# Memory pass in blocks of sixteen time steps, with merged head weights

## The chip, the cores and the metric

The kernel runs on one core of a Trainium2 chip. The metric is the device time of one execution in microseconds, taken as the median of the runs; the profile is of one execution and has its own time. PE is TensorE, PEld its weight loads, DVE VectorE, ACT ScalarE, POOL GpSimd, SP the engine that issues most transfers.

## What is computed

An audio tower with two layers: frames and mel features, an attention with integer softmax, an attention with a routed mixture of experts, then the part that matters here, a memory layer, and a second routed mixture. The memory layer, cut to its core (`x` has 32 rows of 250 time steps of 192 numbers; 8 heads of 64):

```python
q = (x @ w_query.T).reshape(B, S, NH, DK)
k0, v0, g0 = k[0], v[0], sigmoid(x @ w_gate.T)[0]      # of batch row 0 alone
def step(fw, inp):
    q_t, k0_t, v0_t, g0_t = inp
    retrieved = einsum('bhk,hkv->bhv', q_t, fw)
    write = (0.1 * g0_t)[:, None, None] * (k0_t[:, :, None] * v0_t[:, None, :])
    return 0.95 * fw + write, retrieved
return x + retrieved @ w_out.T
```

What is read at step t is so a sum over the earlier steps s of batch row 0 with the weight 0.95^(t-1-s), the same keys and values for all 32 rows.

## The kernel before

The kernel is a sequence of passes, each a block with programs for the five engines that meet at its end. `memory_pass` (L2312 to L2668) follows the first layer's experts and precedes `route_one_pass`. A row is 250 time steps, held as 125 partitions by 2.

Stage A of a row: SP loads its slots, weights and `hx` (L2404 to L2406); GpSimd gathers four sets of expert outputs of 125 rows (L2576); VectorE adds them up (L2624), takes mean and variance (`norm_stats`, L195 to L201), GpSimd the inverse root (`inverse_root`, L189), VectorE normalises (`norm_apply`, L208) to `xl` and writes the sum `hs` (L2639). TensorE turns `xl` (`turn_tokens`, L329), ScalarE copies it to `xT` (L2545), TensorE projects the queries (L2431) and ScalarE copies them to `qT` (L2538).

Stage B: for each of 8 heads TensorE multiplies the keys of row 0 with the row's queries (L2465, L2467), VectorE weighs the 125x375 scores with the table of decays (L2611), and TensorE multiplies them with `vo`, the values of row 0 already taken through the output weights and the gate (L2475). All heads add up in one PSUM tile.

Stage C: VectorE adds `hs` (L2649) to give `h4` and takes the second norm, giving `x5`; TensorE turns it (L329), ScalarE copies it (L2551), TensorE projects the switch (`project_tokens`, L336 and L338), ScalarE copies the logits (L2554); SP stores `h4`, `x5` and the logits (L2410, L2413, L2416).

Row 0 also gives keys, values, gate and `vo` once (`remember`: L2431, L2446, L2453 on TensorE, L2529 and L2533 on ScalarE, L2595 to L2603 on VectorE).

The order is written out by hand: every engine runs `rows_deep(engine, step, depth)`, in which one step handles stage A of a row, stage B of the row before and stage C of the one before that, interleaved head by head. The first and last steps are written out, the middle is a loop in code over pairs of rows.

```python
def lag(b1, b2, h, n):
    row, head = (b1, h - n) if h >= n else (b2, MEM_HEADS + h - n)
    return [(row, head)] if row is not None else []
```

`audio_tower` declares the tensors in HBM and `layouts` the weights' layouts; `constants` holds the decay table.

## Time and profile before

| | |
|---|---|
| median of 3 runs | 5281.08 us (5267.37 to 5285.28) |
| profiled execution, its own time | 5279.68 us |
| its span, first to last instruction | 5277.9 us |
| busy: PE, PEld | 3835.9 us (73%), 2782.2 us (53%) |
| busy: DVE, ACT, POOL | 2762.2 us (52%), 1873.5 us (35%), 668.5 us (13%) |
| mean granted clock of TensorE | 0.762 |

The busy shares are means over a dozen passes with different limits, so the pass that is changed has to be read by itself: windows of the span, groups by line within a window, and the timeline. A row of the timeline has the start, the length, the engine, the line, the operation with what it writes and reads, the number of merged instructions, and in brackets how long the engine had been idle and what ended that. A matmul in f32 shows as two records, a transpose as one. The granted clock is a share of 2.4 GHz.

### The profile page before, as it was taken

How to read it: one execution, taken by the hardware profiler on the slowest of the kernel's cores; microseconds unless marked ns; L12 is line 12 of the kernel's file. 1: busy time of each engine (PE TensorE's matmuls, PEld its weight loads, DVE VectorE, ACT ScalarE, POOL GpSimd, SP SyncE). 2: the span in 40 equal slices, each digit the busy share in tenths (PEclk: the TensorE clock that was granted, in tenths of full speed). 3: DMA queues.
4: the chain of work that ended last, by engine and by line, in shares of the span. 5: the costliest groups of instructions: out<-in, count | busy, mean ns of one | idle time of the engine just before them, and what ended most of it. 6: DMA issues, size and time to landing. Idle time of an engine off the chain costs nothing. (4 is left out here: it accounts for less than half of the span.)

```text
span 5277.9 us, 83418 instructions
## 1 busy us (share of the span) xinstructions
PE 3835.9 (73%) x24679; PEld 2782.2 (53%) x24680; DVE 2762.2 (52%) x5780; ACT 1873.5 (35%) x3654; POOL 668.5 (13%) x666
## 2 busy tenths in 40 slices
PE   3997888858888527999980089997899994009950
PEld 2665655523333224666650079997788883008950
DVE  3666888879999755666641012221444445402222
ACT  0111222258888623555540045554111110004520
POOL 1000000000000000011103610000232230140014
PEclk9997555555555557999985589999899997559975
DMA  3111111111111121222214311112111112121124
GB/s 123 46 44 35 36 35 34 33 28 31 31 31 32 34 79 58 71 68 68 68 54 124 86 53 50 50 50 58 34 47 45 46 48 91 17 73 50 50 81 133
DMA packets 315524, 293.67 MB, mean 56 GB/s; under 512 B 148157, under 2 KB 285065, under 8 KB 313930
## 3 DMA queue, kind: packets, MB, share of 16 engines
q1 hardware_dynamic: 272714, 236.53, 15.4%
q0 software_dynamic: 36864, 37.31, 2.7%
q10 hardware_dynamic: 5888, 19.12, 1.0%
q8 instruction: 28, 0.46, 0.0%
q14 instruction: 30, 0.25, 0.0%
HBM read 156.73 MB, written 135.33 MB: 55 GB/s over the span
## 5 line engine op out<-in xcount | busy, mean ns | idle before, releaser
L2301 DVE COPY experts_w1s<-weights_w 128x1158 f32 x202 | 154.6, 765 | 619.6 <-ACT experts_gT L2271 416.7
L2234 PE MATMUL experts_ps_o<-weights_w,experts_gT 128*128 x2424 | 447.6, 335 | 0.0
L2271 ACT ACTIVATE experts_gT<-experts_ps_h,experts_w1s 128x128 f32<-128x128 f32 x1212 | 334.3, 375 | 286.0 <-PE experts_ps_h L2225 286.0
L2264 ACT ACTIVATE experts_xT<-experts_ps_x,weights_gb 128x128 f32<-128x128 f32 x404 | 162.8, 453 | 742.9 <-PE experts_ps_x L2211 742.9
L2210 PE MATMUL experts_ps_x<-kept_ident,experts_x 128*128 128x128 f32 x202 | 55.9, 277 | 492.5 <-DMA experts_x<-slotted 490.4
L2234 PEld LDWEIGHTS experts_ps_o<-weights_w,experts_gT 128*128 128x128 f32 x2424 | 388.4, 190 | 24.4
L2306 DVE TENSOR_TENSOR experts_out<-experts_ps_o,weights_b 128x192 f32<-128x192 f32 x202 | 72.3, 358 | 544.5 <-PE experts_ps_o L2234 544.5
L1890 DVE TENSOR_REDUCE fattn_top<-fattn_ps_s 125x4 f32<-125x1000 f32 x192 | 230.4, 1200 | 200.2 <-PE fattn_ps_s L1617 199.9
L2475 PE MATMUL mem_ps_o<-mem_vo,mem_sT 125*125 125x192 f32 x1536 | 314.8, 341 | 0.0
L2221 PE MATMUL experts_ps_h<-experts_xT,experts_w1s 128*128 128x128 f32 x2424 | 306.2, 276 | 0.0
L2611 DVE TENSOR_TENSOR mem_sT<-mem_ps_s,mem_decay 125x375 f32<-125x375 f32 x256 | 140.1, 547 | 290.6 <-PE mem_ps_s L2467 278.8
L2210 PEld LDWEIGHTS experts_ps_x<-kept_ident,experts_x 128*128 128x128 f32 x202 | 28.7, 142 | 495.3 <-issue 492.3
L2221 PEld LDWEIGHTS experts_ps_h<-experts_xT,experts_w1s 128*128 128x128 f32 x2424 | 289.2, 193 | 0.0
L2285 POOL DMA_INDIRECT slotted<-experts_rows_x,experts_slots x192 | 228.5, 1190 | 408.6 <-DMA experts_slots<-slots 293.2
L869 DVE TENSOR_REDUCE quant_row_max<-quant_ps_s 125x4 f32<-125x1000 f32 x192 | 229.4, 1195 | 71.9 <-PE quant_ps_s L795 71.9
L1783 ACT ACTIVATE fattn_pT<-fattn_ps_t 125x1000 f32<-125x1000 f32 x192 | 192.7, 1004 | 195.5 <-PE fattn_ps_t L1625 195.4
L2475 PEld LDWEIGHTS mem_ps_o<-mem_vo,mem_sT 125*125 125x125 f32 x1536 | 244.9, 187 | 27.9
L1230 DVE SCALAR_TENSOR_TENSOR isoft_e<-isoft_sq,kept_par,isoft_pw 125x1000 f32<-125x1000 f32 x192 | 240.9, 1255 | 12.4 <-DVE isoft_acc L1254 10.3
L1063 PE MATMUL isoft_ps_oT<-isoft_e,isoft_vf 125*32 125x250 f32 x1536 | 181.8, 624 | 84.9 <-DVE isoft_e L1230 82.8
L1118 ACT ACTIVATE isoft_kn<-isoft_k,kept_par 125x1000 int16<-125x1000 int16 x192 | 216.8, 1129 | 74.9 <-DVE isoft_k L1213 74.9
L1617 PE MATMUL fattn_ps_s<-fattn_kT,fattn_qT 32*125 32x250 f32 x1536 | 219.9, 404 | 14.2 <-DVE fattn_top L1890 7.2
L870 DVE TENSOR_REDUCE quant_least<-quant_ps_s 125x1 f32<-125x1000 f32 x192 | 228.7, 1191 | 0.0
(379 smaller groups left out, 8254.6 us busy)
## 6 DMA issues: line engine op xcount, KB each, us to landing
experts_x<-slotted SPq DMA_DIRECT2D x202, 96.0 KB, 1.9
slot_out<-experts_out SPq DMA_DIRECT2D x202, 96.0 KB, 1.6
slotted<-tok_zeros ACTq DMA_DIRECT2D x12, 1056.0 KB, 15.2
qk<-quant_qk SPq DMA_DIRECT2D x32, 375.0 KB
isoft_qk<-qk SPq DMA_DIRECT2D x32, 375.0 KB
hxl<-fattn_ax SPq DMA_DIRECT2D x32, 375.0 KB
fattn_cx<-hxl SPq DMA_DIRECT2D x32, 375.0 KB
weights_w<-in_w SPq DMA_DIRECT2D x16, 579.0 KB, 12.3
```

The lines of the kernel that those rows point to most:

```text
L869: ch.of(nc.vector.tensor_reduce(row_max[0:TR, r.u, 4 * p:4 * p + 4], s_, AX.X, ALU.max))
L870: nc.vector.tensor_reduce(least[0:TR, p:p + 1], s_, AX.XYZ, ALU.min).then_inc(pair_done, 1)
L1118: nc.scalar.activation(kn[0:TR, p % 2], k[0:TR, p % 2], ACT.Copy, scale=par(keep, "n_step", TR)).then_inc(kn_done, 1)
L1230: nc.vector.scalar_tensor_tensor(e_[0:TR, slot(r, p)], sq[0:TR, p % 2], par(keep, "c_rest", TR), pw[0:TR, slot(r, p)].bitcast(BF16), ALU.a ...
L1617: last = nc.tensor.matmul(ps_s[0:TR, e, i, 0:S], qT[at:at + HPB, r.u, g, i * TR:i * TR + TR], kT[at:at + HPB, r.u, g, :], start=True, stop ...
L1783: nc.scalar.activation(pT[0:TR, p], ps_t[0:TR, :, :, 0:S], ACT.Exp).then_inc(p_done, 1)
L1890: nc.vector.tensor_reduce(top[0:TR, r.u, :, 2 * (p % 2):2 * (p % 2) + 2, p // 2].rearrange("p t h -> p h t"), ps_s[0:TR, :, :, 0:S], AX.X, ...
L2221: nc.tensor.matmul(ps_h[:, r.u, i % 2, at:at + SLOTS], w1s[:, r.u, i * 128:i * 128 + 128], xT[:, r.u, 0, :], start=(i < 2), stop=False, sk ...
L2234: last = nc.tensor.matmul(ps_o[:, r.u, 0:D], gT[:, r.u, i, :], w2[:, bass.ds(e, 1), i, :].squeeze(1), start=(i == 0), stop=(i == HC - 1))
L2271: last = nc.scalar.activation(gT[:, r.u, i, :], ps_h[:, r.u, i % 2, at:at + SLOTS], ACT.Gelu, bias=w1s[:, r.u, W1_BIAS + i:W1_BIAS + i + 1])
L2285: nc.gpsimd.indirect_dma_start(io["slotted"], bass.IndirectOffsetOnAxis(ap=slots[0:TR, r.u, at:at + 1], axis=0), rows_x[0:TR, r.u, t, :], ...
L2475: last = nc.tensor.matmul(ps_o[0:TR, t, 0:D], sT[0:TR, h % 4, i * TR:i * TR + TR], vo[0:TR, j, h, :], start=(h == 0 and j == 0), stop=(h = ...
```

## The change

The pass works in blocks of 16 time steps and batches of 8 rows. Row 0's keys are taken through the query weights as its values are through the output weights (`past_kq`, `past_vo`), so that queries aren't projected: `xl`, turned, meets the merged keys directly. Both are stored to HBM and read back with a partition for each of 16 times and 8 heads, 16 blocks in all. A state per block, 192 by 192, sums up all earlier blocks: `advance` makes 15 of them in a row, once. A tile of 128 is 8 rows by 16 time steps; for each of the 64 tiles `recall_scores` gives the scores within the block, `weigh` masks them, `recall` adds the state's part and the block's part, ScalarE copies the result, SP stores it to `past_y` in HBM, and `load_y` reads it back row by row for stage C.

All engines run the same 48 steps, fully written out. Step n has stage A of row n (n under 32), two tiles (n from 8 to 39: the batch before), and stage C of row n - 16. Steps 1 to 7 have the set-up as well: row 0's keys and values in 1, the merged parts in 2 and 3, the stores in 3, the loads back in 4, the turned keys in 5, the states in 6 and 7. Stage A keeps its operations, with three gather buffers; GpSimd issues two of a row's gathers before the first inverse root and two after it. The diff, cut; helpers that are not shown (`load`, `read_x`, `stage_a`, `apply_a`, `gates`, `value_part`, VectorE's `advance`) have the operations of those before, on the new tiles:

```diff
+        BLOCK, BATCH = 16, 8
+        BLOCKS = (S + BLOCK - 1) // BLOCK
+        LAST = S - (BLOCKS - 1) * BLOCK
+        TILES = B // BATCH * BLOCKS
+        PER_STEP = BLOCKS // BATCH
...
+        yr = c.sb("yr", [128, 2, 2, D])
...
+        STEPS = B + 2 * BATCH
+        PARTS, TURNS, SCAN = (2, 3), 5, (6, 7)
+        HALF_PARTS = MEM_HEADS // len(PARTS)
+        def row_a(n):
+            return n if n < B else None
+        def row_c(n):
+            return n - 2 * BATCH if n >= 2 * BATCH else None
+        def tiles(n):
+            return range((n - BATCH) * PER_STEP, (n - BATCH + 1) * PER_STEP) if BATCH <= n < B + BATCH else ()
+        def scan(n):
+            if n not in SCAN:
+                return ()
+            return range(0, 7) if n == SCAN[0] else range(7, BLOCKS - 1)
...
+            def load_y(b):
+                group = b // BATCH
+                for s in range(4):
+                    sp.wait_ge(y_out[s], 16 * (group + 1) * BLOCKS // 4)
+                wait(sp, h4_done, b - 1)
+                sp.dma_start(yr[0:TR, b % 2], io["past_y"][b, 0:S].rearrange("(t p) d -> p t d", t=2)).then_inc(yr_in[b % 2], 16)
+            for b in range(3):
+                load(b)
             for tile, name in loads:
                 sp.dma_start(tile[:], io[name]).then_inc(loaded, 16)
+            sp.wait_ge(inited, 3)
+            for name in ("past_vo", "past_kq"):
+                sp.dma_start(io[name][8 * S:8 * BLOCK * BLOCKS], zeros[:]).then_inc(padded, 16)
+            for n in range(STEPS):
+                if n + 3 < B:
+                    load(n + 3)
+                if n == PARTS[-1]:
+                    for tile, name, done, stored_ in ((vo, "past_vo", v_done, v_stored), (kq, "past_kq", k_done, k_stored)):
+                        sp.wait_ge(done, 1 + MEM_HEADS)
+                        for t in range(2):
+                            sp.dma_start(io[name][t * 8 * TR:(t + 1) * 8 * TR].rearrange("(p h) d -> p h d", h=MEM_HEADS),
+                                         tile[0:TR, t]).then_inc(stored_, 16)
+                if n == PARTS[-1] + 1:
+                    sp.wait_ge(padded, 32)
+                    sp.wait_ge(k_stored, 32)
+                    sp.dma_start(keysT, io["past_kq"].rearrange("(i p) d -> p i d", p=128)).then_inc(keysT_in, 16)
+                    sp.wait_ge(v_stored, 32)
+                    sp.dma_start(values_, io["past_vo"].rearrange("(i p) d -> p i d", p=128)).then_inc(values_in, 16)
+                for k in tiles(n):
+                    g, i = k // BLOCKS, k % BLOCKS
+                    sp.wait_ge(y_ready, k + 1)
+                    sp.dma_start(io["past_y"][g * BATCH:(g + 1) * BATCH, i * BLOCK:(i + 1) * BLOCK, :], y[:, k % 4])\
+                        .then_inc(y_out[k % 4], 16)
+                if n + 1 < STEPS and row_c(n + 1) is not None:
+                    load_y(row_c(n + 1))
+                if row_c(n) is not None:
+                    b = row_c(n)
+                    sp.wait_ge(h4_done, b + 1)
+                    sp.dma_start(io["h4"][b], h4[0:TR, b % 2]).then_inc(stored[b % 2], 16)
+                    sp.wait_ge(x5_ready, b + 1)
+                    sp.dma_start(io["x5"][b], x5[0:TR, b % 2]).then_inc(stored[b % 2], 16)
+                    sp.wait_ge(logits_done, b + 1)
+                    sp.dma_start(io["logits"][b], logits[0:TR, b % 2]).then_inc(stored[b % 2], 16)
...
+            def key_and_value_parts(n):
+                j, m = n % 2, n // 2
+                for source, w, ps, ps_sem, done in ((kT, wq, ps_m, k_ps, k_done), (vT, wout, ps_y, v_ps, v_done)):
+                    pe.wait_ge(done, n + 1)
...
+                pe.wait_ge(k_done, 1 + MEM_HEADS)
+                pe.wait_ge(keysT_in, 16)
+                for k in range(BLOCKS // 2):
+                    wait(pe, keys_ready, k - 1)
+                    for half in range(2):
+                        for i in range(2):
+                            at = (2 * half + i) * 128
+                            last = nc.tensor.transpose(ps_m[0:DH, k % 2, at:at + 128],
+                                                       keysT[:, 2 * k + i, half * DH:half * DH + DH], keep["ident"][:])
+                    last.then_inc(keys_ps, 1)
...
+            def advance(i):
...
+                wait(pe, state_ready, i - 1)
+                for half in range(2):
+                    last = nc.tensor.matmul(ps_m[0:DH, i % 2, half * D:half * D + D], keysT[:, i, half * DH:half * DH + DH],
+                                            values_[:, i, :], start=True, stop=True)
+                last.then_inc(state_ps, 1)
+            def recall_scores(k):
+                g, i = k // BLOCKS, k % BLOCKS
+                if i == 0:
+                    pe.wait_ge(xT_ready, (g + 1) * BATCH)
+                wait(pe, sm_ready, k - 1)
+                for half in range(2):
+                    last = nc.tensor.matmul(ps_s[:, k % 2, 0:128], keys[:, half, i, :], xT[:, g % 2, half, i, :],
+                                            start=(half == 0), stop=(half == 1))
+                last.then_inc(scores_ps, 1)
+            def recall(k):
+                g, i = k // BLOCKS, k % BLOCKS
+                if k == 0:
+                    pe.wait_ge(v_done, 1 + MEM_HEADS)
+                wait(pe, y_ready, k - 1)
+                if i > 0:
+                    if g == 0:
+                        pe.wait_ge(state_ready, i)
+                    for half in range(2):
+                        nc.tensor.matmul(ps_y[:, k % 2, 0:D], xT[:, g % 2, half, i, :], state[:, i, half, :],
+                                         start=(half == 0), stop=False)
+                pe.wait_ge(sm_ready, k + 1)
+                nc.tensor.matmul(ps_y[:, k % 2, 0:D], sm[:, k % 2, :], values_[:, i, :], start=(i == 0), stop=True)\
+                    .then_inc(y_ps, 1)
+            for n in range(STEPS):
+                if n == 1:
+                    first_keys_and_values()
+                if n in PARTS:
+                    at = PARTS.index(n) * HALF_PARTS
+                    for part in range(at, at + HALF_PARTS):
+                        key_and_value_parts(part)
+                if n == TURNS:
+                    turn_keys()
+                for i in scan(n):
+                    advance(i)
+                for k in tiles(n):
+                    recall_scores(k)
+                for k in tiles(n):
+                    recall(k)
+                if row_a(n) is not None:
+                    pe.wait_ge(xl_ready, n + 1)
+                    wait(pe, xT_ready, n)
+                    turn_tokens(nc, ps_x, xl[:, n % 2], ident).then_inc(xT_ps, 1)
+                if row_c(n) is not None:
+                    b = row_c(n)
+                    pe.wait_ge(x5_ready, b + 1)
+                    wait(pe, logits_done, b)
+                    pe.wait_ge(gate_exp, 1)
+                    turn_tokens(nc, ps_c, x5[:, b % 2], ident).then_inc(x5T_ps, 1)
+                    pe.wait_ge(x5T_ready, b + 1)
+                    project_tokens(nc, ps_c, wswitch, x5T, EXPERTS).then_inc(logits_ps, 1)
...
+                for k in tiles(n):
+                    act.wait_ge(y_ps, k + 1)
+                    wait(act, y_out[k % 4], k // 4 * 16)
+                    nc.scalar.activation(y[:, k % 4], ps_y[:, k % 2, 0:D], ACT.Copy, scale=of_row).then_inc(y_ready, 1)
...
+            def gather(b, choices):
+                if choices[0] == 0:
...
+                for i in choices:
+                    nc.gpsimd.indirect_dma_start(gathered[0:TR, b % 3, i, :], None, io["slot_out"],
+                                                 bass.IndirectOffsetOnAxis(ap=slots[0:TR, b % 4, i:i + 1], axis=0))\
+                        .then_inc(outputs_in[b % 3], 16)
+            gather(0, range(4))
+            gather(1, range(4))
+            for n in range(STEPS):
+                if n + 2 < B:
+                    gather(n + 2, (0, 1))
+                if row_a(n) is not None:
+                    inverse_root(nc, pool, ln1, n)
+                if n + 2 < B:
+                    gather(n + 2, (2, 3))
+                if row_c(n) is not None:
+                    inverse_root(nc, pool, ln2, row_c(n))
...
+            def weigh(k):
+                dve.wait_ge(scores_ps, k + 1)
+                wait(dve, y_ps, k - 1)
+                nc.vector.tensor_tensor(sm[:, k % 2].rearrange("p (b s) -> p b s", b=BATCH),
+                                        ps_s[:, k % 2, 0:128].rearrange("p (b s) -> p b s", b=BATCH),
+                                        mask.unsqueeze(1).to_broadcast([128, BATCH, BLOCK]), ALU.mult).then_inc(sm_ready, 1)
+            def stage_c(b):
+                chc.start(b * c_count)
+                dve.wait_ge(yr_in[b % 2], 16 * (b // 2 + 1))
+                dve.wait_ge(chain_a, (b + 1) * a_count)
+                wait(dve, stored[b % 2], b // 2 * 48)
+                nc.vector.tensor_tensor(h4[0:TR, b % 2], yr[0:TR, b % 2], hs[0:TR, b % HOLD], ALU.add).then_inc(h4_done, 1)
+                dve.wait_ge(h4_done, b + 1)
+                norm_stats(nc, dve, chc, h4[:, b % 2], ln2)
...
+            for n in range(STEPS):
+                if row_a(n) is not None:
+                    stage_a(n)
+                if n == 1:
+                    gates()
+                if n in PARTS:
+                    at = PARTS.index(n) * HALF_PARTS
+                    for part in range(at, at + HALF_PARTS):
+                        value_part(part)
+                if n == SCAN[0]:
+                    dve.wait_ge(keys_ps, BLOCKS // 2)
+                    nc.vector.tensor_scalar(keysT, keysT, to_next, None, ALU.mult).then_inc(scaled, 1)
+                for i in scan(n):
+                    advance(i)
+                for k in tiles(n):
+                    weigh(k)
+                if row_c(n) is not None:
+                    stage_c(row_c(n))
+                if row_a(n) is not None:
+                    apply_a(n)
+                if row_c(n) is not None:
+                    b = row_c(n)
+                    norm_apply(nc, dve, h4[:, b % 2], x5[:, b % 2], ln2, b).then_inc(x5_ready, 1)
...
+        ("past_vo", [MEM_HEADS * 256, D], F32), ("past_kq", [MEM_HEADS * 256, D], F32), ("past_y", [B, 256, D], F32),
...
-        "wq_1": halves(x["L1_attn_w_query"].T)[0:DH],
+        "wq_1": x["L1_attn_w_query"].reshape(MEM // 128, 128, D).transpose(1, 0, 2),
```

## Rows read from the trace of the kernel before

**Rows 1.** Windows: us, busy PE, PEld, DVE, ACT, POOL, granted clock, DMA share, GB/s
```profile
3671.80:4411.10 739.30, 696.55 (x3656) 580.46 (x3656) 323.54 (x915) 84.31 (x166) 203.73 (x195) 0.96 0.17 45
...
3780.00:4360.00 580.00, 580.00 (x3093) 487.00 (x3092) 272.34 (x771) 70.13 (x139) 176.78 (x167) 1.00 0.18 47
...
5150.00:5250.00 100.00, 0.00 (x0) 0.00 (x0) 25.50 (x69) 0.00 (x0) 43.10 (x36) 0.50 0.45 136
...
550.00:600.00 50.00, 44.80 (x146) 29.94 (x145) 43.15 (x53) 10.78 (x12) 0.00 (x0) 0.50 0.12 37
...
3700.00:3750.00 50.00, 38.39 (x153) 28.11 (x151) 13.27 (x37) 5.94 (x10) 7.97 (x7) 0.69 0.08 18
```

**Rows 2.** Groups by line, 3780 to 4360 us: busy, mean ns, idle before
```profile
L2475 PE MATMUL mem_ps_o<-mem_vo,mem_sT 125*125 125x192 f32 x1326 | 271.3, 341 | 0.0
...
L2431 PE MATMUL mem_ps_q<-mem_xT,mem_wq 96*128 96x250 f32 x445 | 106.0, 380 | 0.0
...
L2576 POOL DMA_INDIRECT mem_gathered<-slot_out,mem_slots x112 | 138.0, 1232 | 52.7 <-issue 35.3 <-DMA mem_hx<-hx 17.4
```

**Rows 3.** Timeline: the logits copy of two neighbouring rows, and the last store
```profile
4005.40 0.18 ACT L2554 ACTIVATE mem_logits<-mem_ps_c 125x16 f32<-125x16 f32 x1 [2.25 <-PE mem_ps_c L338]
...
4026.41 0.18 ACT L2554 ACTIVATE mem_logits<-mem_ps_c 125x16 f32<-125x16 f32 x1 [2.25 <-PE mem_ps_c L338]
...
4410.85 0.26 SPq L2416 DMA_DIRECT2D logits<-mem_logits  x1
```

**Rows 4.** Timeline: a gather, and row 0's stage A
```profile
3687.07 1.21 POOL L2576 DMA_INDIRECT mem_gathered<-slot_out,mem_slots  x1 [0.30 <-issue]
...
3692.66 0.74 DVE L2624 SCALAR_TENSOR_TENSOR mem_h<-mem_gathered,mem_weights,mem_hx 125x192 f32<-125x192 f32 x2 [24.66 <-DMA mem_gathered<-slot_out,mem_slots]
...
3695.58 0.17 DVE L201 TENSOR_SCALAR mem_n_ve<-mem_n_mv 125x2 f32<-125x2 f32 x1
...
3695.84 0.72 POOL L189 TENSOR_TENSOR mem_n_rstd<-mem_n_ve,mem_n_half 125x2 f32<-125x2 f32 x1 [6.04 <-DVE mem_n_ve L201]
...
3697.40 0.56 DVE L2639 TENSOR_TENSOR mem_hs<-mem_h,mem_xl 125x384 f32<-125x384 f32 x1
```

**Rows 5.** Timeline: TensorE early in the pass and at its end
```profile
3697.51 1.04 PE L329 MATMUL mem_ps_x<-kept_ident,mem_xl 125*96 125x125 f32 x4 [30.47 <-DVE mem_xl L208]
...
3739.11 1.96 PE L2475 MATMUL mem_ps_o<-mem_vo,mem_sT 125*125 125x192 f32 x6
...
4402.23 2.19 PE L2475 MATMUL mem_ps_o<-mem_vo,mem_sT 125*125 125x192 f32 x12
```

**Rows 6.** Timeline: row 0's keys, gate and two of its value parts
```profile
3699.22 5.60 PE L2431 MATMUL mem_ps_s<-mem_xT,mem_wk 96*128 96x250 f32 x16 [0.67 <-ACT mem_xT L2545]
...
3712.04 0.18 ACT L2533 ACTIVATE mem_gate<-mem_ps_s 125x16 f32<-125x16 f32 x1
...
3714.49 1.01 PE L2453 MATMUL mem_ps_s<-mem_wout,mem_vT 64*125 64x192 f32 x4 [0.92 <-DVE mem_vo L2603]
...
3716.34 1.00 PE L2453 MATMUL mem_ps_s<-mem_wout,mem_vT 64*125 64x192 f32 x4 [0.84 <-DVE mem_vo L2603]
```

**Rows 7.** Transfers: one of hx, who awaited it, two DMA-view rows
```profile
4028.67 0.26 SPq L2406 DMA_DIRECT2D mem_hx<-hx  x1
...
4033.22 1.28 POOL L2576 DMA_INDIRECT mem_gathered<-slot_out,mem_slots  x1 [1.09 <-DMA mem_hx<-hx]
...
experts_x<-slotted SPq DMA_DIRECT2D x202, 96.0 KB, 1.9
...
q8 instruction: 5, 0.08, 0.1%
```

**Rows 8.** Timeline: stage C of the last row
```profile
4404.46 0.56 DVE L2649 TENSOR_TENSOR mem_h<-mem_ps_o,mem_hs 125x384 f32<-125x384 f32 x1 [3.45 <-PE mem_ps_o L2475]
...
4408.53 0.58 ACT L2551 ACTIVATE mem_x5T<-mem_ps_c 96x500 f32<-96x500 f32 x1 [5.88 <-PE mem_ps_c L329]
...
4410.57 0.18 ACT L2554 ACTIVATE mem_logits<-mem_ps_c 125x16 f32<-125x16 f32 x1 [1.47 <-PE mem_ps_c L338]
```

432 lines of the change are left out of this document (182 added, 250 removed).

## Prediction

> **What bounds the kernel now.** I read the windows of the span first. The memory pass lasts from its first weight load at 3671.8 us to its last store at 4411.1, 739.3 us of the 5277.9, and it is the only pass the diff touches: every other pass keeps its instructions, so the whole answer is how long the new pass takes. In its middle TensorE is busy for 580.00 of 580 us at a granted clock of 1.00, VectorE for 272 us, GpSimd for 177 [rows 1]. The groups by line show where that goes: the value matmuls of L2475 alone hold TensorE 271 us of the 580, the query projections of L2431 another 106 [rows 2]. Two logits copies a row apart, in order of time, give the period, 4026.41 - 4005.40 = 21.0 us, and the last one the end [rows 3]. TensorE binds, and nothing else is near it.
>
> **What the change removes.** Per row: eight projections, sixteen score and twenty-four value matmuls on TensorE, eight 125x375 weighings on VectorE, two query copies on ScalarE. What stays per row is the gather, two norms, two turns and the switch projection. Per step come two tiles (four score and six recall matmuls, two weighings, two copies). The 32 rows run through 48 steps instead of 34, eight with only stage A, eight with A and tiles, sixteen with all, eight with tiles and C, eight with C.
>
> **Durations.** GpSimd issues a gather each 1.21 + 0.30 = 1.52 us; stage A on VectorE runs from 3692.66 to 3695.75 = 3.1 us; the inverse root takes 0.72, with its waits 0.85; the apply plus sum ends 1.3 us after its start [rows 4]. TensorE needs two prices. Six records of 192 columns took 1.96 us at 3739 and twelve took 2.19 at 4402; four turns took 1.04 us early in the pass [rows 5]. These are the 1.2 and 2.4 GHz levels: 0.33 and 0.18 us a record of 192 columns, and I scale the 128-column records to 0.25 and 0.12. A step with everything has twelve recall records, eight score records, eight turns and eight switch records: at the low level 3.9 + 2.0 + 2.1 + 1.9 = 9.9 us, at the high one 2.2 + 1.0 + 1.2 + 1.3 = 5.7, plus 0.85 for the x5T copy it waits for and some semaphores: **10.9 or 6.6 us**.
>
> **Set-up, steps 0 to 7.** (a) To the first row's xl: 25.6 us now; the row loads go ahead of the weights, so 22. (b) From there to row 1's xl, because VectorE waits for the gates first: projections begin at 3699.22, gate exponent at 3712.04 [rows 6]; with two more copies 18. (c) Eight parts in steps 2 and 3: now one part per 1.85 us (3714.49 to 3716.34) [rows 6]; with the key part between, 2.1; with stage A and apply 22.5 for both steps. VectorE stands behind each part, and stage A, GpSimd's root and TensorE's turn behind VectorE. (d) The round trip through HBM: four stores of 750 KB, then keys of 1536 KB are read back (values follow under the next term). Low end: 136 GB/s, what the output pass sustains with rows of the same 125 partitions [rows 1], 22.6 us for the stores; high end: sixteen serial transfers like hx, 187.5 KB in 4.5 us (issued 4028.67, awaited at 4033.22) [rows 7], 73 us. SP issues all four without waits, so nearer the low end: 28, and 11 for the keys (ends 11 and 16 x 1.9 = 30 us [rows 7]): 39. SP stands in these waits, with the loads of row 8 on behind it; rows up to 7 are already asked for. (e) Eight groups of four key turns at 1.05, the scaling of 3072 columns about 3 (at most 4.5, eight times the 0.56 us that 384 columns took [rows 4]), fifteen state advances at 4 x 0.33 = 1.3, the steps' own stage A, apply and turn: 36.5. Each wait here is on the path, since steps 5 to 7 queue on TensorE behind the turns, and VectorE behind the advances. Sum **138 us** (112 to 170).
>
> **Steps 8 to 15.** GpSimd binds: four gathers 6.1 + one root 0.95 = 7.05; TensorE at the low level about 6.9 beside it. 7.2 x 8 = **57.6**.
>
> **Steps 16 to 31.** A chain closes on itself: stage A 3.1, root with its waits 1.05, two gathers 3.0, second root 0.85, x5 apply 0.85: 8.9 us, if TensorE is at the high level. At the low level TensorE itself needs 10.9. The sum depends on the clock. A stretch where TensorE is busy 44.8 of 50 us but in pieces stands at 0.50; this pass's own set-up, busy 38.4 of 50, at 0.69 [rows 1]. The second is the nearest, same tiles and engine, so I take the middle, 9.9 x 16 = **158.4**. SP issues nine transfers a step, each about 0.4 us apart [rows 7]; the yr load, behind the y stores, lands in about 4.5 us, just within the step. Weighings (two of at most the 0.56 us that 384 columns take [rows 4]) and y copies I cost at nothing: VectorE waits for the second root meanwhile and ScalarE is nearly idle; with that cover gone they would add about 1 us a step.
>
> The Trainium skill, "TensorE: Matmul & The Clock Gate", Part 1 (the HAM clock gate) and its section on HAM oscillation, says that dense work releases the half rate and that waits between bursts bring it back, burst by burst. That speaks against this change, which leaves TensorE idle between bursts: by it every step would rise and fall again, between the two ends, as taken. By the 0.50 row alone every step would stay low, 10.9, and the sum would be 25 us more.
>
> **Steps 32 to 39.** Scores, weighing 0.3, stage C 2.05, root 0.95, apply 0.7, turn, copy, projection in series: 10.3 low, 8.0 high, taken 9.2 x 8 = **73.6**. **Steps 40 to 47.** Stage C to logits takes 6.3 us (4404.46 to 4410.75) [rows 8]; the load of yr two rows on is issued only behind these logits on SP and takes 0.8 + 4.5, so two rows take about 12.4: 6.2 x 8 = **49.6** (low end 5.5 each). **Rest.** Four group borders where the y store must land before SP loads yr, 1.9 us each less some slack: 6. Last row's end, more semaphores to clear: 5 (bounds 3 and 9).
>
> **Sum.** 138 + 57.6 + 158.4 + 73.6 + 49.6 + 6 + 5 = 488 us against 739.3, 251 less. The profiled execution took 5279.68, so 5029; it lies 1.4 us under the median of the runs, well inside their spread of 18.
>
> **Rivals.** *Clock high throughout*: GpSimd and VectorE set the steps. Steps 16 to 31 lose 16 us, 32 to 39 10, the last 6, the set-up 15: 4982. For it: a dense run of matmuls in each step, and GpSimd and VectorE then set an even beat; against: the 0.50 row, where a busier TensorE stayed low.
>
> *Clock low and HBM slow*: 10.9 and 10.3 add 25 us, 30 more for the round trip, 5 at the borders: 5089. For it: the 0.50 row; and four 187.5 KB transfers a step, where the pass moved 45 GB/s in all [rows 1].
>
> *Not pipelined after all*: if each step's yr load had to follow that step's own recall, a step would be 10.9 + 1.9 + 0.8 + 4.5 = 18.1 in 24 steps: 5029 + 24 x 8.25 = 5227. Against it: SP loads yr one step ahead of stage C.
>
> *Slower than before, by instruction loading*: now the row loop is code that repeats and the pass drew only 5 packets on one instruction queue [rows 7]; after, all 48 steps are written out on five engines. If each step waited for code on its chain, it decides from 251 / 48 = 5.2 us a step on; two waits of 3.2 us, between the 1.9 and 4.5 us of other loads [rows 7], in each step would be 307 us: 5336. Against it: the first steps of the pass, written out already, wait for named engines [rows 6].
>
> **Chances.** Forecast 0.50, clock high 0.20, clock low and HBM slow 0.25, not pipelined 0.02, slower by code 0.03. A measurement tells about 0.3%, 16 us, from no change. Only the last two cases, or their milder halves, come near zero: faster 0.96, same 0.01, slower 0.03. The range, 4965 to 5100, takes in the first three cases, with the set-up's ends (112 to 170) laid about them, and leaves out the last two and the far corners, under 2 in 10.
>
> **What would show it.** In the new profile: steps 16 to 31 should come 8.9 to 10.9 us apart by their logits copies, VectorE's x5 apply waiting for GpSimd or TensorE full; a gap on TensorE ahead of the key turns, ended by the load of the keys, of some 35 us after the last part; first tile near 138 us after the pass begins; a granted clock between 0.5 and 1.0 in the tile steps; GpSimd about 250 us busy or issuing. I am wrong if the set-up is over 170 us, if a step takes more than 11.5 us, if SP's issue is what steps wait for, or if idle time with no releaser stands ahead of instructions throughout.

## The result and the profile after

The changed kernel took 5001.65 us (median of 4 runs, 4994.47 to 5010.30), the kernel before 5283.18 (4 runs): a ratio of 0.9473, with a 95% interval of 0.9446 to 0.9500. The profiled execution took 4995.77, its span 4993.9. The time is inside the predicted range, and 27 us under the forecast of 5029.

The first view is the timeline of the changed kernel (start, duration, engine, line, output and input, and in brackets the idle time ahead of it and what ended that). These rows are where one stretch of the pass ends and the next begins:

```profile
3660.20 0.30 SPq L2442 DMA_DIRECT2D mem_slots<-slots  x1
...
3681.51 0.67 DVE L208 TENSOR_SCALAR mem_xl<-mem_h,mem_n_mv,mem_n_rstd 125x192 f32<-125x192 f32 x2 [0.84 <-POOL mem_n_rstd L189]
...
3697.09 0.67 DVE L208 TENSOR_SCALAR mem_xl<-mem_h,mem_n_mv,mem_n_rstd 125x192 f32<-125x192 f32 x2
...
3717.84 0.81 DVE L208 TENSOR_SCALAR mem_xl<-mem_h,mem_n_mv,mem_n_rstd 125x192 f32<-125x192 f32 x2
...
3717.95 0.64 SPq L2467 DMA_DIRECT2D past_vo<-mem_vo  x2
...
3745.22 0.40 SPq L2472 DMA_DIRECT2D mem_kq<-past_kq  x1
...
3752.88 5.01 PE L2538 MATMUL mem_ps_m<-kept_ident,mem_kq 128*96 128x128 f32 x24 [27.98 <-DMA mem_kq<-past_kq]
...
3761.52 5.47 PE L2550 MATMUL mem_ps_m<-mem_vo,mem_kq 128*96 128x192 f32 x28 [1.88 <-DMA mem_vo<-past_vo]
...
3779.43 1.16 PE L2561 MATMUL mem_ps_s<-mem_xT,mem_keys 96*128 96x128 f32 x8 [0.73 <-ACT mem_xT L2623]
...
3832.65 2.08 PE L2561 MATMUL mem_ps_s<-mem_xT,mem_keys 96*128 96x128 f32 x8 [0.73 <-ACT mem_xT L2623]
...
3995.97 1.14 PE L2561 MATMUL mem_ps_s<-mem_xT,mem_keys 96*128 96x128 f32 x8
...
4071.15 0.18 ACT L2664 ACTIVATE mem_logits<-mem_ps_c 125x16 f32<-125x16 f32 x1 [2.00 <-PE mem_ps_c L338]
...
4123.14 0.18 ACT L2664 ACTIVATE mem_logits<-mem_ps_c 125x16 f32<-125x16 f32 x1 [2.00 <-DMA x<-mem_x]
...
4123.35 0.26 SPq L2489 DMA_DIRECT2D logits<-mem_logits  x1
...
4128.85 0.29 SPq L2841 DMA_DIRECT2D route_logits<-logits  x1
```

The reader can lay the prediction's terms against the differences between these starts:

| term | predicted, us | measured, us |
|---|---|---|
| a, to row 0's xl | 22 | 21.3 |
| b, to row 1's xl | 18 | 15.6 |
| c, parts, to row 3's xl | 22.5 | 20.8 |
| d, HBM round trip, to the key turns | 39 | 35.0 |
| e, turns and states, to the first scores | 36.5 | 26.6 |
| set-up | 138 | 119.2 |
| steps 8 to 15 | 57.6 | 53.2 |
| steps 16 to 31 | 158.4 | 163.3 |
| steps 32 to 39 | 73.6 | 75.2 |
| steps 40 to 47 | 49.6 | 52.0 |
| the borders, inside the measured steps | 6 | |
| first load to last logits copy | 483 | 463 |

From the last logits store to the next pass's first load are 5.5 us; before they were 4.3 (that load began at 4415.11, the store is in [rows 3]). The rest lies outside: the pass begins at 3660.2 instead of 3671.8 [rows 1], behind code that is the same. In the twelve runs below it begins between 3655.8 and 3672.6, so I count that as scatter between executions, and judge the prediction by the pass: 463 us for 483.

The windows over these stretches (us, busy PE, PEld, DVE, ACT, POOL with counts, granted clock, DMA share, GB/s) answer to [rows 1]:

```profile
3753.00:3779.40 26.40, 19.12 (x104) 14.30 (x104) 18.07 (x42) 6.38 (x14) 15.29 (x14) 0.92 0.49 123
3779.00:3832.00 53.00, 39.46 (x188) 34.08 (x188) 33.94 (x114) 11.64 (x33) 41.84 (x39) 0.74 0.44 110
3832.00:3996.00 164.00, 121.63 (x569) 107.76 (x569) 102.69 (x351) 36.27 (x97) 97.57 (x89) 0.69 0.43 125
3996.00:4071.00 75.00, 55.89 (x254) 50.47 (x253) 22.48 (x80) 12.85 (x32) 5.51 (x8) 0.68 0.28 84
4071.00:4123.00 52.00, 23.34 (x97) 19.16 (x96) 18.10 (x64) 6.12 (x16) 5.50 (x8) 0.50 0.31 97
```

TensorE, full before, is busy for 74% of steps 16 to 31, GpSimd for 59%, VectorE for 63%: in the mean nothing is full, so waits set the step. The logits copies of rows 3 to 6 show that steps are uneven (8.1, 12.9 and 8.4 us apart):

```profile
3875.83 0.18 ACT L2664 ACTIVATE mem_logits<-mem_ps_c 125x16 f32<-125x16 f32 x1 [2.00 <-PE mem_ps_c L338]
...
3883.93 0.18 ACT L2664 ACTIVATE mem_logits<-mem_ps_c 125x16 f32<-125x16 f32 x1 [1.19 <-PE mem_ps_c L338]
...
3896.81 0.18 ACT L2664 ACTIVATE mem_logits<-mem_ps_c 125x16 f32<-125x16 f32 x1 [2.00 <-PE mem_ps_c L338]
...
3905.18 0.18 ACT L2664 ACTIVATE mem_logits<-mem_ps_c 125x16 f32<-125x16 f32 x1 [1.19 <-PE mem_ps_c L338]
```

Inside the long step the timeline shows a chain of late work, from a gather that waits for its row's hx to the turn of x5:

```profile
3876.03 0.26 SPq L2489 DMA_DIRECT2D logits<-mem_logits  x1
...
3877.43 0.71 SPq L2444 DMA_DIRECT2D mem_hx<-hx  x1
...
3883.69 1.14 PE L2561 MATMUL mem_ps_s<-mem_xT,mem_keys 96*128 96x128 f32 x8
...
3884.81 1.28 POOL L2680 DMA_INDIRECT mem_gathered<-slot_out,mem_slots  x1 [4.25 <-issue]
...
3887.22 0.56 DVE L2769 TENSOR_TENSOR mem_h<-mem_yr,mem_hs 125x384 f32<-125x384 f32 x1 [2.06 <-DMA mem_yr<-past_y]
...
3887.64 0.73 POOL L189 TENSOR_TENSOR mem_n_rstd<-mem_n_ve,mem_n_half 125x2 f32<-125x2 f32 x1
...
3888.94 0.99 DVE L208 TENSOR_SCALAR mem_xl<-mem_h,mem_n_mv,mem_n_rstd 125x192 f32<-125x192 f32 x2
...
3889.98 0.83 PE L329 MATMUL mem_ps_x<-kept_ident,mem_xl 125*96 125x125 f32 x4 [3.20 <-DVE mem_xl L208]
...
3891.64 0.73 POOL L189 TENSOR_TENSOR mem_n_rstd<-mem_n_ve,mem_n_half 125x2 f32<-125x2 f32 x1
...
3892.40 0.67 DVE L208 TENSOR_SCALAR mem_x<-mem_h,mem_n_mv,mem_n_rstd 125x192 f32<-125x192 f32 x2 [1.88 <-POOL mem_n_rstd L189]
...
3893.12 1.07 PE L329 MATMUL mem_ps_c<-kept_ident,mem_x 125*96 125x125 f32 x4 [2.31 <-DVE mem_x L208]
...
3896.57 2.05 PE L2561 MATMUL mem_ps_s<-mem_xT,mem_keys 96*128 96x128 f32 x8
```

GpSimd stood 4.25 us before the first gather (the row gives no releaser but the issue; the view of hx below has it); the first root queues behind two gathers (3887.64), VectorE waited 2.06 us for yr, TensorE 3.20 us for xl, the second root queues behind two further gathers (3891.64), and TensorE waits 2.31 us for x5. Then eight score records take 2.05 us instead of 1.14: the clock has fallen in the waits. The views of the tiles hx (3780 to 4010 us) and yr (the whole pass) name the two transfers, in us and times:

```profile
  POOL mem_gathered L2680: 27.9, 9
```

```profile
  DVE mem_h L2769: 50.1, 19
```

All nine waits for hx lie in steps 16 to 31. Of those for yr only seven do, 14.5 us; 10.0 us lie in steps 32 to 39 and 25.6 in the last eight.

Why hx comes late can be read from the first two rows of the long step: SP issues the next row's loads only behind the logits store of the step before, and that store stands in SP's program until ScalarE has copied the logits (3875.83). The hx load then went out at 3877.43, and GpSimd waited for it until 3884.81, 7.4 us later. In steps 16 to 31 (3832 to 3996) SP stood for the logits copies 31.5 us in 14 times:

```profile
SPq L2489 <- ACT mem_logits L2664: 31.5, 14, 3.6
```

### The profile page after: what moved, and what is told of

The parts are those of the page before. It is cut to its first block and busy times, and to the rows that moved or that the text cites. A ratio compares the mean times of both kernels' runs of the same rounds, so it can differ in the third digit from the quotient of the medians.

```text
span 4993.9 us, 76866 instructions
## 1 busy us (share of the span) xinstructions
PE 3417.4 (68%) x22355; PEld 2442.5 (49%) x22356; DVE 2662.9 (53%) x5608; ACT 1874.4 (38%) x3711; POOL 673.4 (13%) x665
## 5 line engine op out<-in xcount | busy, mean ns | idle before, releaser
L1230 DVE SCALAR_TENSOR_TENSOR isoft_e<-isoft_sq,kept_par,isoft_pw 125x1000 f32<-125x1000 f32 x192 | 240.8, 1254 | 12.4 <-DVE isoft_acc L1254 10.3
L345 PE MATMUL quant_ps_qk<-quant_xnT,kept_wqkv 96*128 96x250 f32 x384 | 209.8, 649 | 18.4 <-DMA quant_xnT<-xnT 15.3
L1123 ACT ACTIVATE isoft_sq<-isoft_rem,kept_par 125x1000 f32<-125x1000 int16 x192 | 215.8, 1124 | 3.3 <-DVE isoft_rem L1224 3.3
L1625 PE MATMUL fattn_ps_t<-fattn_qT,fattn_kT 32*125 32x250 f32 x1536 | 215.7, 398 | 1.2 <-ACT fattn_pT L1783 1.0
## 6 DMA issues: line engine op xcount, KB each, us to landing
weights_w<-in_w SPq DMA_DIRECT2D x16, 579.0 KB, 12.2
```

Source lines behind the costliest of these rows:

```text
L1123: nc.scalar.activation(sq[0:TR, p % 2], rem[0:TR, p % 2], ACT.Square, bias=par(keep, "b_half", TR)).then_inc(sq_ready, 1)
L1230: nc.vector.scalar_tensor_tensor(e_[0:TR, slot(r, p)], sq[0:TR, p % 2], par(keep, "c_rest", TR), pw[0:TR, slot(r, p)].bitcast(BF16), ALU.a ...
L1625: last = nc.tensor.matmul(ps_t[0:TR, e, i, 0:S], kT[at:at + HPB, r.u, g, i * TR:i * TR + TR], qT[at:at + HPB, r.u, g, :], start=True, stop ...
```

## The experiments

The question is what sets steps 16 to 31: the prediction's mix of GpSimd's loop and TensorE's clock, late loads of hx and yr, or a loop through TensorE's own queue. Two runs go at the set-up. Of each run: mean us a step, from the copies of xT (rows 8 to 15) and of the logits (rows 0 to 15, 15 to 23, 23 to 31); the pass from its first load to its last logits copy, all from one profiled execution; the ratio to the kernel before with its interval, from four runs of the change and five of each other kernel. e4 leaves steps 16 to 47 as they are and has 10.03, 9.23 and 6.80 us there, so a few tenths in the columns 32-39 and 40-47 tell nothing.

| run | 8-15 | 16-31 | 32-39 | 40-47 | pass | ratio |
|---|---|---|---|---|---|---|
| the change | 6.62 | 10.03 | 9.37 | 6.50 | 462.9 | 0.9473 (0.9446-0.9500) |
| e1_rows_early | 6.62 | 9.73 | 8.85 | 6.76 | 460.2 | 0.9475 (0.9460-0.9489) |
| e2_yr_early | 6.62 | 9.86 | 7.57 | 6.26 | 443.3 | 0.9444 (0.9431-0.9458) |
| e3_filler | 6.65 | 9.92 | 9.12 | 6.87 | 464.6 | 0.9471 (0.9455-0.9486) |
| e4_stores_early | 6.65 | 10.03 | 9.23 | 6.80 | 456.9 | 0.9464 (0.9451-0.9477) |
| e5_both_loads | 6.66 | 8.77 | 7.64 | 6.16 | 432.1 | 0.9422 (0.9407-0.9437) |
| e6_lag | 6.62 | 8.95 | 6.69 | 5.84 | 425.2 | 0.9426 (0.9413-0.9440) |
| e7_loads_and_lag | 6.64 | 8.37 | 6.21 | 5.44 | 415.0 | 0.9383 (0.9367-0.9398) |
| e8_loads_lag_fill | 6.58 | 8.56 | 5.69 | 5.76 | 416.2 | 0.9386 (0.9370-0.9401) |
| e9_three_gathers | 5.97 | 9.80 | 8.81 | 6.57 | 452.6 | 0.9442 (0.9429-0.9455) |
| e10_shift_c | 6.66 | 8.08 | 5.53 | 5.20 | 410.0 | 0.9381 (0.9368-0.9393) |
| e11_setup | 6.65 | 8.45 | 5.61 | 5.81 | 405.1 | 0.9356 (0.9343-0.9369) |
| e12_all | 6.71 | 8.08 | 5.86 | 5.13 | 399.0 | 0.9345 (0.9323-0.9368) |

**Row loads earlier (e1).**

```diff
-        hx = c.sb("hx", [128, 4, 2, D])
+        hx = c.sb("hx", [128, 6, 2, D])
...
-                if n + 3 < B:
-                    load(n + 3)
+                if n + 5 < B:
+                    load(n + 5)
```

> Slots, weights and hx get six buffers instead of four, so that a row's loads are issued two steps earlier; nothing else changes. In the changed kernel GpSimd waited nine times, 27.9 us in all, for a row's hx load before it could issue that row's gathers, and the inverse roots stand behind the gathers on its queue. Theory 'late rows' (the long steps of 16 to 31 are long because hx lands late, which the prediction did not count): these waits go, steps 16 to 31 fall from 10.0 us to 8.5 to 9.0, the pass gets 15 to 25 us shorter (463 to some 443), ratio to the kernel before 0.943. Theory 'loop and clock' (the prediction: VectorE's and GpSimd's loop 8.9 us at the full clock, TensorE 10.9 at half): only a wait is moved, GpSimd waits for VectorE's statistics or TensorE fills up instead, the steps stay at 9.7 to 10.1, ratio 0.946 to 0.948.

The hx view of this run names nobody who waited. Yet the step fell by 0.3 us alone, and by step and ratio this run came out as the prediction's own theory said; only e5 below shows otherwise. The waits of 3844 to 4004 us (who, for what, us, times, longest) show where the rest went:

```profile
POOL mem_n_rstd L189 <- DVE mem_n_ve L201: 43.5, 31, 4.4
...
DVE mem_h L2771 <- DMA mem_yr<-past_y: 23.2, 10, 4.9
```

In the change the same two were 19.3 and 14.5 us (3832 to 3996). The next wait took the place of the one removed, and the two rows' loads that now come in the set-up moved the first scores from 119.2 to 123.2 us after the pass's begin.

**yr earlier (e2).**

```diff
-        yr = c.sb("yr", [128, 2, 2, D])
+        yr = c.sb("yr", [128, 3, 2, D])
...
-                if n + 1 < STEPS and row_c(n + 1) is not None:
-                    load_y(row_c(n + 1))
+                for ahead in (1, 2):
+                    b = row_c(n + ahead)
+                    if b is not None and b < B and (b % BATCH == 0) == (ahead == 1):
+                        load_y(b)
```

> yr gets three buffers and is loaded two steps ahead of its stage C, except for the first row of each group of eight, whose y is stored only one step ahead. VectorE waited 50.1 us in 19 times for yr. Theory 'late yr' (the prediction costed the yr load as just within the step): most of these waits go; steps 16 to 31 fall by about 0.9 us each (14.6 us of waits in 16 steps), steps 40 to 47, which come 5.5 and 6.9 us apart in turn, all fall to about 5.5, so that the pass is 15 to 25 us shorter, ratio 0.943. Theory 'loop and clock': in steps 16 to 31 the next wait takes their place and only the last eight gain, 5 us or less, ratio 0.946 to 0.948.

The size is as the theory of the late yr said, 19.6 us, the place is not: steps 32 to 39 gave 14 of them, steps 16 to 31 only 0.2 us each where 0.9 was expected. Copies of the logits there now come 6.9 us apart, five times in a row:

```profile
4035.18 0.18 ACT L2666 ACTIVATE mem_logits<-mem_ps_c 125x16 f32<-125x16 f32 x1 [1.19 <-PE mem_ps_c L338]
...
4042.09 0.18 ACT L2666 ACTIVATE mem_logits<-mem_ps_c 125x16 f32<-125x16 f32 x1 [1.19 <-PE mem_ps_c L338]
```

**TensorE filled (e3).**

```diff
+            def fill(n, count):
+                for _ in range(count if n >= 2 * BATCH else 0):
+                    nc.tensor.transpose(ps_m[:, 0, 0:128], keep["ident"][:], keep["ident"][:])
...
+                    fill(n, 3)
                     pe.wait_ge(xl_ready, n + 1)
```

> In steps 16 and later TensorE gets eight more transposes of the identity, whose result nothing reads: three ahead of its wait for xl, three ahead of its wait for x5, two ahead of its wait for x5T. This tests the half clock as the cause of the long steps. Theory 'clock' (the prediction: 10.9 us where TensorE is at half rate, 8.9 where it isn't): the waits are filled, the granted clock in steps 16 to 31 rises from about 0.70 to over 0.9, two score records no longer take 0.33 us and over but 0.19, and the steps fall to about 9.0 us, the pass some 15 to 25 us shorter. Theory 'late transfers': the clock may rise, but the long steps stay where the loads of hx and yr are late, steps 9.7 to 10.2 us; at most 5 us gained, or up to 10 us lost by the added records in steps that did not wait.

```profile
3852.00:4003.00 151.00, 116.25 (x651) 106.19 (x650) 96.68 (x330) 33.37 (x89) 92.29 (x85) 0.79 0.45 132
```

The clock rose to 0.79, not to over 0.9, the step fell by 0.1 us, and the ratio is that of the change. By the prediction's own scale (10.9 us at 0.5, 8.9 at 1.0) a rise by 0.10 would be worth 0.4 us, less the time of the eight added records. So the clock was moved only a part of the way, and the run alone does not settle its share.

**Both loads (e5); TensorE's turns a step later (e6); both (e7); both and filled (e8).** The edit of e6, on TensorE (ScalarE follows, SP stores the logits a step later):

```diff
             for n in range(STEPS):
+                if n > 0 and row_a(n - 1) is not None:
+                    pe.wait_ge(xl_ready, n)
+                    turn_tokens(nc, ps_x, xl[:, (n - 1) % 2], ident).then_inc(xT_ps, 1)
...
-                if row_c(n) is not None:
-                    b = row_c(n)
+                if row_c(n - 1) is not None:
+                    b = row_c(n - 1)
                     pe.wait_ge(x5_ready, b + 1)
```

> The row loads two steps earlier (as in the first experiment) and the yr loads one step earlier (as in the second), together; alone the first took steps 16 to 31 from 10.03 to 9.73 us and the second to 9.86, with another wait growing each time. Theory 'late transfers' (each loses to the other, so that only both together free the step): steps 16 to 31 fall to 8.5 to 9.0 us, the pass from 463 to some 425, ratio 0.940. Theory 'TensorE's order' (a loop closes through TensorE's own queue: x5 apply 0.7, its turn, the x5T copy, the logits, the next step's scores, the weighing, stage C 2.0, the second root 1.0; by the rows of the changed kernel some 7.9 us at the full clock and 10.0 at half): steps 16 to 31 stay at 9.4 to 9.8, the pass gets to some 440, ratio 0.944.

> TensorE turns xl and x5 one step later than before: xl of the step before ahead of the tiles, x5 of the step before and its logits behind the tiles; h4, x5 and logits get a third buffer, the pass has a 49th step. The loads are as in the change. This takes TensorE's waits for xl and x5 out of a step (18 and some 17 us in steps 16 to 31) and opens the loop from x5 through TensorE's queue back to stage C. Theory 'TensorE's order': steps 16 to 31 fall from 10.0 to 8.5 to 9.2 us, steps 32 to 39 from 9.4 to 7 to 8.5, the pass is 15 to 30 us shorter, ratio 0.942 to 0.944. Theory 'late transfers': the loads' waits stay and the steps with them, 9.7 to 10.2, less than 8 us gained, ratio 0.946 to 0.948.

> The earlier loads and TensorE's later turns together. If both make the step, neither is left: what remains is GpSimd's four gathers and two roots, about 7.6 us with their gaps, VectorE's own work of some 6.5 us, or TensorE's records, 7.4 us as they ran in the change: steps 16 to 31 at 7.6 to 8.4 us, steps 32 to 39 at 6 to 7, the pass at 400 to 420, ratio 0.936 to 0.939. If something else sets the step (the transfer engines' share of 0.44 for the four transfers of 187.5 KB and the y stores, or TensorE's half clock), it stays above 9 us and the pass above 430.

> As the one before, with eight more transposes of the identity per step from step 16 on, whose result nothing reads (four at the step's start, four ahead of the wait for x5T). In the earlier filler run the granted clock of steps 16 to 31 rose from 0.69 to 0.79 and the step fell by 0.1 us. Theory 'clock' (with the other waits gone TensorE's records set the step): the clock rises again and the step falls by over 0.4 us against the one before. Theory 'GpSimd and the transfers': no gain, the step the same within 0.2 us, or longer by the fillers' own time, 8 records of 0.15 to 0.3 us.

e5's step, 8.77 us, is inside the range of the late transfers; its pass and its ratio are between the two theories. The loads bring 0.3 and 0.2 us alone and 1.3 together. GpSimd's work is the same in e5 and the granted clock 0.72 (3847 to 3991 us), so the step is under the 8.9 us for which the prediction's loop needed the full clock. By the prediction's scale the rise from 0.69 to 0.72 would account for 0.1 of the 1.3 us.

e6, with the loads of the change, takes off 1.1 us, as the theory of TensorE's order said (steps 32 to 39 fell further than it said, to 6.69). But the edit moves two things. TensorE's wait for xl fell from 18.2 to 4.3 us (3829 to 3976, against 3832 to 3996 in the change); and since SP stores the logits a step later too, the next loads no longer stand behind the logits of the step before: SP's wait for the logits copies fell from 31.5 to 16.0 us, GpSimd's for hx from 27.9 to 16.9, VectorE's for yr from 14.5 to 10.0. So e6 does not tell TensorE's order from SP's, and no run moves one without the other.

Both edits together give 1.7 us, less than their sum: each had hidden part of the other. That late loads bound the step is shown (e5); with the loads early, the later turns and logits bring 0.4 us more (e7 against e5), of which TensorE's order is a part of unknown size. e7 ends at the top of what was expected. Filling TensorE gains nothing there (e8), but the clock is at 0.78 with and without it (3848 to 3990 and 3850 to 3989 us), so e8 says nothing of the clock.

**A gather less (e9).**

```diff
-                    gather(n + 2, (2, 3))
+                    gather(n + 2, (2, 3) if n + 2 < BATCH else (2,))
```

> The change with one of a row's four gathers left out from row 8 on (the second token half's second choice; VectorE adds what an earlier row left in the buffer, so that part of the expert outputs is not the row's own). It frees GpSimd of 1.5 us a step. The prediction named GpSimd twice: as the bound of steps 8 to 15 and as a link of the 8.9 us loop of steps 16 to 31. If it is the bound of steps 8 to 15, they fall from 6.6 to 5.1 to 5.4 us. If the GpSimd loop sets steps 16 to 31, they fall by 1.0 to 1.5 us too, and the pass is 28 to 36 us shorter (ratio 0.941); if TensorE's order and late loads set them, as the last runs suggest, they fall by 0.5 at most and the pass is 10 to 18 us shorter (ratio 0.944 to 0.945).

Steps 8 to 15 fell by 0.65 us where GpSimd was freed of 1.5, and to 5.97 instead of the 5.1 to 5.4 expected: GpSimd is their bound, but another stands close behind it. The score records of three steps in a row begin 6.60 and 3.66 us apart, the first step with TensorE at half clock (eight records in 1.92 us, against 1.06):

```profile
3793.49 1.92 PE L2561 MATMUL mem_ps_s<-mem_xT,mem_keys 96*128 96x128 f32 x8
...
3800.09 1.26 PE L2561 MATMUL mem_ps_s<-mem_xT,mem_keys 96*128 96x128 f32 x8
...
3803.75 1.06 PE L2561 MATMUL mem_ps_s<-mem_xT,mem_keys 96*128 96x128 f32 x8
```

Steps 16 to 31 fell by 0.2 us, not by 1.0 to 1.5: GpSimd's loop did not set them.

**Stage C a step later (e10); one gather moved behind the second root (e12, with all else).**

```diff
-            return n - 2 * BATCH if 2 * BATCH <= n < B + 2 * BATCH else None
+            return n - 2 * BATCH - 1 if 2 * BATCH < n <= B + 2 * BATCH else None
```

> The earlier loads and later turns together (415 us), and stage C one step later: a row's second half now comes seventeen steps behind its first, in a pass of 50 steps, so that the first row of a group no longer loads yr right behind the last y store of its group. The prediction gave the four borders 6 us in all. By that the further step costs as much as it saves: the pass 413 to 420 us. Theory 'borders': in the run without it rows 7 to 8 took 15.6 us where their neighbours took 8, and rows 23 to 24 10.0 where they took 5; these go, and some 11 us with them, less 4 to 5 for the further step: the pass 405 to 410 us, ratio 0.937.

> Everything that gained so far in one kernel (row and yr loads earlier, TensorE's turns a step later, stage C a step later, the set-up's transfers in the other order), and one change of GpSimd's queue: one of the two gathers that stood ahead of the second root now stands behind it. In the run with the later stage C steps 16 to 31 came 8.1 us apart, in the order second root, x5 apply, stage A, first root, two gathers, second root: the prediction's loop. Theory 'that loop now sets the step': with one gather less in it steps 16 to 31 fall to 7.3 to 7.7 us, near the 7.4 that GpSimd needs for four gathers and two roots; the pass comes to 387 to 394 us, ratio 0.931 to 0.933. Theory 'GpSimd's whole queue, or the transfers, set it': the order changes nothing, 8.0 to 8.4 us a step, the pass 398 to 402, ratio 0.934 to 0.935.

The pass of e10 is 5 us shorter in spite of its further step, its ratio that of e7: nothing that can be measured. The border between rows 7 and 8 shrank from 15.6 us in e7 to 12.2, but stayed. With the loads early and the turns later, the loop of the prediction does show in it, second root to second root, 8.1 us:

```profile
3893.89 0.72 POOL L189 TENSOR_TENSOR mem_n_rstd<-mem_n_ve,mem_n_half 125x2 f32<-125x2 f32 x1
...
3894.65 0.67 DVE L208 TENSOR_SCALAR mem_x<-mem_h,mem_n_mv,mem_n_rstd 125x192 f32<-125x192 f32 x2 [1.33 <-POOL mem_n_rstd L189]
...
3895.24 0.74 DVE L2721 SCALAR_TENSOR_TENSOR mem_h<-mem_gathered,mem_weights,mem_hx 125x192 f32<-125x192 f32 x2
...
3898.21 0.72 POOL L189 TENSOR_TENSOR mem_n_rstd<-mem_n_ve,mem_n_half 125x2 f32<-125x2 f32 x1 [0.36 <-DVE mem_n_ve L201]
...
3899.16 1.28 POOL L2686 DMA_INDIRECT mem_gathered<-slot_out,mem_slots  x1 [0.22 <-issue]
...
3900.74 1.22 POOL L2686 DMA_INDIRECT mem_gathered<-slot_out,mem_slots  x1 [0.30 <-issue]
...
3901.99 0.73 POOL L189 TENSOR_TENSOR mem_n_rstd<-mem_n_ve,mem_n_half 125x2 f32<-125x2 f32 x1
```

e12, which takes one gather out of that loop, has the same mean of 8.08 us, and its pass and ratio too are as the theory of GpSimd's whole queue or the transfers said. Without the step between rows 7 and 8, though, the others come to 7.57 us in e12 and 7.79 in e10, and in e12 that step is 15.2 us. It waits for a transfer: VectorE stood 9.53 us for row 8's yr, 1.9 us before SP issued the load behind two y stores, and 7.7 after. Of its group's yr loads it is the one that is issued one step ahead and not two.

```profile
3907.71 1.20 SPq L2480 DMA_DIRECT2D past_y<-mem_y  x2
...
3909.08 2.85 SPq L2451 DMA_DIRECT2D mem_yr<-past_y  x2
...
3916.76 0.56 DVE L2777 TENSOR_TENSOR mem_h<-mem_yr,mem_hs 125x384 f32<-125x384 f32 x1 [9.53 <-DMA mem_yr<-past_y]
```

Whether GpSimd's whole queue or the transfers hold the other steps near 7.6 us stays open.

**The set-up's transfers (e4 on the change, e11 on e7).** The parts' time half `j` is now `n // 4` instead of `n % 2`; e11 also stores the keys first and asks for the two further rows only behind the values load.

```diff
-                if n == PARTS[-1]:
+                if n in PARTS:
...
-                        sp.wait_ge(done, 1 + MEM_HEADS)
-                        for t in range(2):
+                        t = PARTS.index(n)
+                        sp.wait_ge(done, 1 + HALF_PARTS * (t + 1))
```

> The eight key and value parts are done for the first half of the time steps in step 2 and for the second half in step 3, so that the first half's two stores (1.5 MB) go out at the end of step 2 instead of the end of step 3, about 10 us sooner. In the changed kernel 27 us lie between the first of the four stores and the load of the keys, and TensorE waits 28 us for that load. Theory 'the stores move 3 MB at a rate that the transfer engines set' (some 112 GB/s here; the prediction took 28 us for them by a rate): half of the store time goes beside step 3, the keys are loaded 8 to 11 us earlier and the pass is 8 to 11 us shorter, ratio 0.945. Theory 'the stores' time is mostly the last store's own way to HBM, or the row load that stands ahead of the keys load on SP': less than 4 us gained, ratio 0.947.

> The earlier loads and later turns together (415 us; first score record 124.9 us after the pass begins), with the set-up's transfers in another order: the two further rows that are loaded ahead are asked for only behind the values load, the first half's stores go out after step 2 (as in the fourth experiment, which gained 6 us), and the key stores ahead of the value stores. If what stands on the transfer queues ahead of the keys load sets the set-up, the keys are asked for some 15 us earlier than at 90.9 us, and the first score record comes at 106 to 112 us, the pass 13 to 18 us shorter, 397 to 402, ratio 0.935. If it is the rate of all 6 MB of the round trip, the key order gains nothing: 113 to 116 and 405 us.

In e4 the keys load goes out 78.2 us after the pass's begin instead of 85.0, and the pass is 6.1 us shorter: between the two theories, less than 4 and 8 to 11. The ratio alone can't tell it from the change. In e11 the keys are asked for at 70.1 instead of 90.9, but the first scores come at 114.1 us, as the theory of the rate of all 6 MB said. The pass is 9.9 us shorter than e7's, and the ratio is lower too, 0.9356 for 0.9383, with intervals that overlap only at their ends (0.9369 and 0.9367). Which of the edits of e11 brought that, no run shows.

e11 and e12 are the best versions, 1.2 and 1.4% under the change by their ratios to the kernel before; their intervals overlap.

## Why the prediction was right, and where it was not

**What bound the kernel** was told rightly: TensorE's value and query records are gone, and the pass went from 739 to 463 us.

**Set-up, too long by 19 us.** Terms a, b, c are within 2.4 us, the order of the waits is as told: the gap on TensorE ahead of the key turns was 27.98 us, ended by the keys load, and the keys load began 27.3 us behind the first store, for which I had 28. The mis-sized term is e. I priced turns and state matmuls at the half clock; the window of 3753 to 3779 has 0.92. 24 turn records took 5.01 us, 0.21 each, where I had 0.26. The scaling, bounded from a shape an eighth as wide, took 1.82 us instead of 3. The keys landed in 7.7 us instead of 11.

**Steps 8 to 15** were bound by GpSimd as told, at 6.6 us for 7.2; e9 adds that another bound stands 0.65 us behind. TensorE at half clock, in the first of the three steps shown, may be it; that is not shown.

**Steps 16 to 39: the sizes were right, their cause was not.** I took 9.9 us as the middle of a loop through GpSimd (8.9) and of TensorE at half clock (10.9). The measured 10.03 lies there by luck: e9 shortened GpSimd's loop and e3 moved the clock a part of the way, and neither moved the step by over 0.25 us, while e5, which touches only the loads, took off 1.3. Three steps of the prediction failed. The yr load was to land "just within the step", and VectorE waited for it 14.5 us in seven of the sixteen steps. The hx load, read off [rows 7] as 4.5 us, had no term in the step, and GpSimd waited for it 27.9 us. And TensorE's records were taken as a sum, though TensorE takes xl, x5 and the next scores in order, so that a wait for one holds up the rest. e5 shows what the two loads cost together; what TensorE's order costs by itself is not shown. For steps 40 to 47 I had seen that SP's loads stand behind the logits; they did in steps 16 to 31 too.

Two of my signs of being wrong came with this: four of the fifteen steps between the logits copies of rows 0 to 15 took more than 11.5 us (11.6 to 12.9), and what the late gathers waited for was in part SP's issue.

In steps 32 to 39 I laid scores, weighing, stage C and projection in series, 8.0 us at the full clock, and took 9.2. e2 shows 6.9 with the yr load alone moved, so the series is shorter than I took it and the measured 9.4 holds waits for that load.

Of the clock the changed kernel shows both levels, burst by burst: 1.14 and 2.05 us for the same eight score records, a step apart. The Trainium skill, "TensorE: Matmul & The Clock Gate", in its section on HAM oscillation, says that a burst which follows a wait can start at the half rate again; the trace agrees, with the 2.05 us behind waits of 3.20 and 2.31 us.

**Steps 40 to 47** came 5.4 and 6.9 us apart in turn, two rows in 12.4, for the reason given (the yr load two rows on waits behind the logits on SP): e2, which moves it, has 4.9 to 6.1.

**Borders and end.** In the change the steps at the three inner borders took 12.3, 11.9 and 9.3 us, 2.3 to 2.8 us over the means of 10.03, 9.37 and 6.50 of their stretches, so 6 us in all was of the right size; once the steps got shorter, the first border cost 4 to 8 us by itself. The end cost 1.2 us more than before, not 5, and less than the 3 that I had as its lower bound.

**The rivals.** The clock stayed at 0.65 over the pass, so "high throughout" did not come; nor did "clock low and HBM slow": steps 16 to 31 took 10.0 us in the mean, not 10.9, and the round trip 35 us, not 69. "Not pipelined" would have made 18.1 us a step. "Slower by code" did not come either: the two instruction queues moved 35 and 42 packets in the whole execution, 28 and 30 before, and the long idle times of the step shown are traced to hx, yr, xl and x5.

## What to carry to other kernels

When a pass stops being bound by one engine, the waits that were hidden set it, and several of them together: list each transfer's issue, what stands ahead of it on its queue, and who waits for it, before pricing the engines. Removing one such wait shows little (0.2 and 0.3 us a step here) until the next one is gone too (1.3 us), so judge them in pairs. Ask also what else an edit moves: e6 reordered TensorE, and freed SP's queue with it. A sum can come out right by a cause that isn't there; here only the runs that moved GpSimd alone and the loads alone told so.

## What the runs showed that I had not expected

A transfer that SP issues behind the large stores is held up at the issue itself: the hx load behind the four stores of the set-up took 11.71 us to issue, against about 0.34 in the free queue.

```profile
3685.13 0.34 SPq L2444 DMA_DIRECT2D mem_hx<-hx  x1
...
3720.74 5.26 SPq L2442 DMA_DIRECT2D mem_slots<-slots  x1
...
3727.77 11.71 SPq L2444 DMA_DIRECT2D mem_hx<-hx  x1
```

In the tile steps the issue is short (0.35 us) and the landing late: the yr load, issued behind two y stores, landed some 5 us after its issue in the change (3882.07 to 3887.2) and 7.7 in e12. The Trainium skill, "DMA: Bandwidth & Descriptors", section "Queues, rings and completion order", says that each DMA engine consumes a queue's descriptors in ring order. The late landings agree with it; the order itself no run here shows.

Eight further TensorE records a step, with nothing else changed, raised the granted clock of steps 16 to 31 from 0.69 to 0.79, and bought 0.1 us.
